# Rounded outputs of a third LSTM class made by a VectorE product instead of a ScalarE copy, with new instruction orders

**Profiler page.** How to read it: one execution, slowest core, us unless ns; L and a number is a source line. 1 busy time by engine, 2 the same in 40 slices (tenths; PEclk the granted TensorE clock), 3 DMA queues, 4 the chain that set the end, 5 groups by cost and what they waited for, 6 DMA issues and landing times.

```text
span 468.7 us, 7638 instructions
## 1 busy us (share of the span) xinstructions
PE 447.3 (95%) x2519; PEld 386.3 (82%) x2519; DVE 371.8 (79%) x928; ACT 355.6 (76%) x730; POOL 101.4 (22%) x158
## 2 busy tenths in 40 slices
PE   8999999999999999999999999999989979999992
PEld 6887887799998887899998888899967669889562
DVE  2578887767885789789895999999938989799656
ACT  4383789977776997887887988788779968897323
POOL 4263232020321301103243000014440005121003
PEclk9999999999999999999999999999999999999997
DMA  7811001301002300000424000003340002210003
GB/s 229 305 46 45 24 0 46 90 2 45 2 24 67 92 1 2 0 1 24 135 69 114 22 1 2 0 2 113 92 125 33 1 1 61 75 47 1 0 0 90
DMA packets 29546, 23.77 MB, mean 51 GB/s; under 512 B 2578, under 2 KB 25620, under 8 KB 29252
## 3 DMA queue, kind: packets, MB, share of 16 engines
q1 hardware_dynamic: 28356, 20.15, 14.0%
q0 software_dynamic: 1152, 3.15, 2.3%
HBM read 15.95 MB, written 7.34 MB: 50 GB/s over the span
## 4 chain that ended last, share of the span: by engine, by line
PE 72%; DVE 13%; ACT 9%; issue 4%; DMA 2%; POOL 1%; ACTq 0%; POOLq 0%; DVEq 0%
PE ps L1070 13%; PE ps L1072 13%; PE ps L1071 13%; PE ps L1150 7%; PE ps L1146 6%; PE ps L1147 6%; ACT gates L605 4%; PE ps L1240 2%; PE ps L1099 2%; PE ps L1083 2%; DMA x_in<-x 2%; PE ps L1260 1%; PE ps L1178 1%; DVE stats L881 1%; PE ps L1090 1%
## 5 line engine op out<-in xcount | busy, mean ns | idle before, releaser
L605 ACT ACTIVATE gates<-ps,lbias 128x256 f32<-128x256 f32 (+3 forms) x312 | 161.0, 569 | 24.4 <-PE ps L1150 20.8
L1070 PE MATMUL ps<-h_t,wl_s 128*128 128x256 f32 (+3 forms) x240 | 81.3, 339 | 1.5 <-DVE h_t L942 1.4
L1071 PE MATMUL ps<-h_t,wl_s 128*128 128x256 f32 (+3 forms) x240 | 78.9, 329 | 0.0
L1072 PE MATMUL ps<-h_t,wl_s 128*128 128x256 f32 (+3 forms) x240 | 78.8, 329 | 0.0
L1146 PE MATMUL ps<-rec,wl_s 128*128 128x256 f32 (+3 forms) x192 | 59.0, 313 | 1.4 <-DVE rec L853 1.4
L1147 PE MATMUL ps<-rec,wl_s 128*128 128x256 f32 (+3 forms) x192 | 58.8, 312 | 0.0
L683 ACT ACTIVATE gates<-cell 128x512 f32<-128x512 f32 (+3 forms) x88 | 45.1, 521 | 10.7 <-DVE cell L836 9.3
L1150 PE MATMUL ps<-rec,wl_s 128*128 128x256 f32 (+3 forms) x192 | 52.7, 315 | 0.2 <-DVE rec L874 0.2
L1070 PEld LDWEIGHTS ps<-h_t,wl_s 128*128 128x128 f32 x240 | 45.5, 190 | 7.6 <-DVE h_t L942 1.9
L1072 PEld LDWEIGHTS ps<-h_t,wl_s 128*128 128x128 f32 x240 | 45.4, 189 | 3.2
L1071 PEld LDWEIGHTS ps<-h_t,wl_s 128*128 128x128 f32 x240 | 45.5, 189 | 2.9
(11 more groups left out here) (196 smaller groups left out, 1040.8 us busy)
## 6 DMA issues: line engine op xcount, KB each, us to landing
x_in<-x SPq DMA_DIRECT2D x16, 256.0 KB, 3.1
res<-x SPq DMA_DIRECT2D x16, 256.0 KB, 3.1
out<-res SPq DMA_DIRECT2D x15, 256.0 KB, 2.6
rows_d<-res SPq DMA_DIRECT2D x12, 256.0 KB, 2.6
res<-adjT SPq DMA_DIRECT2D x4, 256.0 KB, 5.6
gates<-w_ih SPq DMA_DIRECT2D x1, 1024.0 KB, 7.4
gates<-w_hh SPq DMA_DIRECT2D x1, 1024.0 KB, 9.7
res<-consts SPq DMA_DIRECT2D x1, 449.0 KB, 6.8
```

Of the source, the lines that this page charges most:

```text
L605: act.activation(gates[:, s, g, 0:w], gate_bank(p, t, k, i, g)[:, 0:w], ACT.Tanh if g == GG else ACT.Sigmoid, bias=lbias[:, 0, p - 1, g:g ...
L1070: mm(o, l[HI], r[HI], start=start, stop=False)
L1071: mm(o, l[HI], r[LO], start=False, stop=False)
L1072: return mm(o, l[LO], r[HI], start=False, stop=stop)
```

**Timings so far.**

| Stretch of the span | length | TensorE busy | VectorE busy | ScalarE busy |
|---|---|---|---|---|
| whole span | 468.7 us | 447.32 | 371.83 | 355.64 |
| 158 to 270 us | 112 us | 111.68 | 94.72 | 94.06 |
| 270 to 375 us | 105 us | 100.57 | 91.23 | 89.67 |
| 375 to 420 us | 45 us | 41.55 | 39.83 | 37.01 |
| 420 to 468.7 us | 48.7 us | 37.93 | 34.77 | 22.05 |

**Reference program.**

```python
h = relu(einsum('ts,bsh->bth', adj, x @ Wg0 + bg0))       # x: 16 x 512 x 128
h = relu(einsum('ts,bsh->bth', adj, h @ Wg1 + bg1))
for p in range(1, 5):                                     # class p: windows of p tokens
    wins = h[:, :nw * p, :].reshape(B * nw, p, H)
    for t in range(p):                                    # LSTM over the window
        g = wins[:, t] @ Wih.T + hs @ Whh.T + bias        # gates i, f, g, o
        c = sigmoid(f) * c + sigmoid(i) * tanh(g)
        hs = sigmoid(o) * tanh(c)
    h = h.at[:, last token of each window, :].set(hs)
x = layernorm(x + h)
# then graph attention over 256 edges, a residual and a second layernorm
```

**Modification.** Class 3 joins class 4 in the set whose `R` is a VectorE product: gate o times the hyperbolic tangent, written straight into the rounded tile, besides the state's own product. The `R` jobs of class 3 leave ScalarE's order and stand in VectorE's, mostly right behind `S` or ahead of it. The orders of TensorE, ScalarE, VectorE, GpSimd and SyncE, and the PSUM banks, are searched anew; no other code changes.

```diff
-FAST = (4,)
+FAST = (3, 4)
 ...
 ACT_ORDER = """
 ...
-    TC211 g301 R211 TC301 o301 2: U1 0: R301 i300 g300 o300 TC300 2: Z1 0: R300 g311 1: Y3 0: i311 f311 o311 2: Z0
+    R211 i301 o301 g301 g300 i300 TC301 2: U1 0: TC300 2: Z0 1: Y3 3: X0 0: o300 g311 i311 f311 o311 TC311 2: Z1 0:
 ...
 DVE_ORDER = """
 ...
-    Z0 0: S211 C301 D211 S301 2: U1 0: D301 C300 2: Z1 0: S300 1: Y3 0: D300 1: YL3 0: C311 S311 D311 C310 S310 D310
-    C321 S321 D321 C320 C400 S320 R400 S400 D320 D400 2: U3 0: C401 S401 R401 D401 C410 2: U2 0: S410 R410 D410 N0
+    Y3 0: C301 2: Z0 0: C300 R301 S301 D301 1: YL3 0: R300 S300 2: U1 0: D300 C311 2: Z1 0: S311 R311 D311 C310 R310
+    S310 D310 C321 R321 S321 D321 C320 R320 S320 D320 C400 R400 S400 D400 2: U3 0: C401 2: U2 0: S401 R401 D401 C410
 ...
```

More of the change, by code:

```diff
@@ L77 @@
 PE_ORDER = """
[L78 to L92, removed]
@@ L93 @@
-    L301@507 2: O0@1 3: L300@426 2: O1@3 O2@0 O3@5 3: L311@7124 L310@6307 L321@1245 L320@6307 L401@214 N0@5 L400@630
-    N1@7 N2@1 L411@4253 L410@6024 L421@5310 L420@6235 L431@1407 OX2@3 L430@2651 NP1@4 OX1@0 GM0@7265 NP0@1 GM1 GM2
-    GX2 GX1 GX0 GX3 Q0@4 Q1@1 LG@6 SD SC V1@2 OX0@7 OX3@54 V0@1 AB1@2 AB0@6 MW0@1 MW1@2 OE0 O0 OE1 O1 OE2 O2 OE3 O3
+    U0@0 W@12 U1@3 Z0@4 U2@5 Z1@6 Y0@7 U3@0 Z2@1 Y1@2 1: U0@3 0: H0@4 Z3@6 Y2@5 1: U1@7 0: Y3@0 H1@1 H2@2 1: Z0@6 0:
+    P@5 H3@4 1: U2@3 0: E@70 L102@125 L101@461 1: Y0@2 0: L100@461 1: Z1@0 Z2@7 0: L103@543 1: Y1@6 U3@1 0: L200@054
@@ new lines @@
+    L201@351 2: U0@0 1: Z3@4 0: LN@3 L210@1570 1: Y2@6 0: L211@1257 2: U1@0 1: Y3@3 0: L301@261 2: Z0@5 0: L300@472
+    2: U2@1 0: L311@6745 2: Z1@3 0: L310@2706 L321@4532 L320@7065 L400@432 L401@076 2: U3@5 0: N2@3 N0@6 L410@7420
+    L411@5147 L420@2065 N1@4 L421@1702 L430@5647 L431@1206 1: H2@3 H0@4 0: N3@5 1: H1@7 H3@2 2: Y0@1 Y1@6 1:
+    L100@035 2: Z2@4 1: L101@720 L102@135 2: Z3@7 1: L200@623 2: Y3@1 1: L103@705 3: U1@6 0: GX1@2 GX3@0 1: L201@354
+    0: GX2@7 GX0@1 1: L210@5324 L211@0532 0: Q0@4 Q1@7 1: L301@601 3: Z1@3 0: SC@5 3: U3@4 0: V1@0 3: U0@7 1:
@@ new lines @@
+    L311@2163 L300@541 0: AB1@2 AB0@6 2: Y2@3 0: V0@4 1: L321@5146 L310@1354 0: MW1@7 MW0@6 1: L400@023 L320@1540 0:
+    O0@3 3: Z0@2 0: O3@7 O1@6 1: L401@514 0: O2@0 1: L410@3461 3: U2@5 1: L411@0374 L420@1630 N0@7 L421@4163 N1@7
+    L430@0431 N2@6 L431@0734 2: H1@1 1: N3@2 2: H2@0 H0@7 H3@3 3: Y0@4 Y1@6 2: L100@215 L102@073 L101@241 L103@560
+    L200@724 3: Z2@3 Z3@1 1: GX3@6 2: L201@527 1: GX0@0 GX1@4 3: Y3@1 1: GX2@5 2: L210@2703 L211@7260 1: Q0@3 2:
+    L301@527 1: Q1@4 3: Y2@6 2: L300@025 1: SC@3 2: L311@7405 1: V1@2 V0@7 2: L310@3401 1: AB0@7 AB1@3 2: L321@0152
@@ new lines @@
+    1: MW1@4 MW0@7 2: L320@6013 1: O2@5 2: L401@240 L400@761 1: O0@3 O3@5 O1@2 2: L410@0476 L411@1204 L420@7632 N2@1
+    L421@4056 L430@7320 N1@1 L431@4536 N0@2 3: H3@7 2: N3@0 3: H1@4 H2@5 H0@1 L102@362 L100@074 L101@513 L103@620
+    L201@745 2: GX2@1 GX3@6 GX1@3 GX0@2 3: L200@047 2: Q1@6 Q0@3 V0@1 V1@4 SC@2 3: L210@0763 L211@5412 2: AB1@6
+    AB0@0 MW0@3 MW1@7 3: L301@412 2: O0@6 3: L300@057 2: O1@3 3: L311@4126 2: O2@0 3: L310@5742 2: O3@3 3: L321@1605
+    L320@7423 L401@610 N0@5 L400@472 N1@3 N2@1 L411@6507 L410@2456 L421@0715 L420@4270 L431@1653 OX2@7 L430@4206
@@ L96 @@
+    OX0@5 NP1@1 GM0@3420 NP0@6 GM1 GM2 GX2 GX1 GX0 GX3 Q0@1 Q1@6 LG@2 SD SC V1@4 V0@3 OX3@01 OX1@6 AB0@4 AB1@2 MW0@3
+    MW1@4 OE1 O1 OE0 O0 OE2 O2 OE3 O3
 """
 ACT_ORDER = """
-    X0 CA0 CA1 CA2 CA3 X1 U0 W X2 U1 X3 Z0 1: X0 0: U2 Z1 Y0 1: X1 0: U3 Y1 LW H0 Z3 Z2 1: U0 X2 0: Y3 Y2 1: U1 X3
-    0: H1 1: Z1 0: H2 1: Z0 0: H3 1: U2 2: X0 0: i100 g100 i101 g101 o100 o101 i102 g102 o102 TC102 TC100 TC101 R100
-    o103 R101 i103 g103 R102 i200 1: U3 0: TC103 g201 R103 i201 o201 g200 o200 TC200 2: X2 0: R200 TC201 2: U0 0:
@@ L101 @@
-    R201 2: X1 1: Y0 Z2 0: g210 i210 1: Y1 0: f210 o210 LN TC210 1: Y2 0: g211 R210 i211 f211 o211 i301 1: Z3 0:
-    TC211 g301 R211 TC301 o301 2: U1 0: R301 i300 g300 o300 TC300 2: Z1 0: R300 g311 1: Y3 0: i311 f311 o311 2: Z0
-    0: g310 TC311 i310 R311 o310 f310 2: X3 0: TC310 3: X0 0: R310 i321 g321 f321 o321 TC321 R321 g320 i320 f320
-    o320 g400 i400 TC320 TC400 o400 R320 2: U3 0: g401 i401 o401 TC401 g410 f410 i410 2: U2 0: o410 TC410 i411 f411
-    g411 o411 3: X1 0: TC411 f420 g420 o420 i420 i421 TC420 g421 o421 f421 i430 TC421 f430 o430 A0 g431 i431 f431
@@ L106 @@
[L106 to L125, removed]
@@ L126 @@
-    o320 g401 o401 i401 TC320 g400 TC401 R320 i400 o400 2: F3 3: TC400 g411 i411 f411 o411 TC411 g410 i410 f410 A0
-    g421 i421 f421 TC410 o410 o421 TC421 XH0 A2 f420 g420 i420 o420 XH2 i431 TC420 g431 f431 o431 A1 TC431 XH1 i430
-    g430 f430 o430 TC430 HP1 HP0 GX2 GX0 Q0 Q1 V1 SC V0 MW0 MW1 F0 F1 F3
+    X0 CA0 CA1 CA2 CA3 X1 U0 W X2 U1 X3 Z0 1: X0 0: U2 Z1 Y0 U3 1: X1 0: LW Z2 1: X2 U0 0: Y1 H0 Z3 1: X3 0: Y2 1:
+    U1 0: H1 Y3 H2 H3 1: Z0 2: X0 1: U2 0: i102 g102 i101 g101 o101 o102 i100 g100 o100 TC100 1: Z1 0: i103 g103
@@ new lines @@
+    R100 TC101 TC102 o103 R102 R101 TC103 1: U3 0: g200 R103 i200 o200 i201 o201 g201 TC200 TC201 R200 2: X2 U0 1:
+    Z2 2: X1 1: Y0 Y1 0: i210 g210 R201 f210 o210 LN 1: Y2 0: g211 TC210 i211 f211 1: Z3 0: o211 TC211 R210 2: X3 0:
+    R211 i301 o301 g301 g300 i300 TC301 2: U1 0: TC300 2: Z0 1: Y3 3: X0 0: o300 g311 i311 f311 o311 TC311 2: Z1 0:
+    i310 g310 f310 o310 TC310 g321 i321 f321 o321 TC321 g320 i320 f320 o320 g400 TC320 o401 g401 i400 o400 TC400 2:
+    U3 0: i401 2: U2 0: TC401 g410 i410 f410 o410 TC410 i411 f411 g411 o411 3: X1 0: g420 TC411 i420 o420 f420 TC420
@@ new lines @@
+    g421 i421 o421 f421 g430 TC421 f430 i430 o430 A0 g431 TC430 i431 o431 f431 A2 1: H2 0: TC431 A1 1: H0 H1 H3 0:
+    A3 2: Y0 1: i100 g100 2: Y1 1: o100 i101 TC100 g101 R100 g102 TC101 i102 2: Z3 1: TC102 o101 o102 i200 R101 g200
+    g103 o200 TC200 R102 o103 2: Z2 1: R200 i103 2: Y3 0: GX1 1: g201 i201 o201 TC103 0: GX3 1: TC201 3: X3 1: R201
+    i210 R103 g210 f210 o210 0: GX2 1: TC210 3: U1 0: GX0 1: i211 R210 f211 g211 0: Q0 Q1 1: TC211 g301 o211 o301
+    i301 3: Z1 1: TC301 R211 3: U3 0: SC 3: X2 U0 1: g311 i311 f311 o311 g300 i300 TC311 o300 TC300 0: V0 2: Y2 1:
@@ new lines @@
+    g321 i321 f321 o321 0: V1 1: TC321 g310 i310 f310 o310 TC310 0: MW1 1: i400 o400 g400 0: MW0 1: TC400 g320 i320
+    f320 o320 TC320 o401 g401 i401 0: F0 1: i410 g410 TC401 o410 f410 0: F1 1: TC410 0: F2 1: g411 i411 f411 o411
+    TC411 i420 g420 f420 0: F3 1: o420 i421 TC420 o421 g421 f421 i430 TC421 f430 g430 o430 3: Z0 U2 1: i431 g431
+    f431 TC430 TC431 o431 A0 2: H1 1: A1 A2 2: H2 1: A3 2: H0 H3 3: Y0 2: i100 g100 3: Y1 2: o100 TC100 i102 g102
+    R100 i101 g101 o102 TC102 o101 g103 TC101 i103 R102 R101 g200 i200 o103 TC103 o200 TC200 3: Z3 2: i201 g201 R200
@@ new lines @@
+    1: GX0 2: o201 TC201 1: GX3 2: R103 R201 3: Z2 2: g210 i210 f210 o210 TC210 1: GX2 GX1 2: R210 g211 i211 f211
+    o211 TC211 g301 i301 R211 1: Q0 2: TC301 1: Q1 2: o301 i300 o300 g300 3: Y3 Y2 2: TC300 i311 g311 f311 1: SC V0
+    2: i310 f310 o310 TC311 o311 1: V1 2: g310 i321 g321 f321 TC310 1: MW1 2: TC321 1: MW0 2: o321 g320 i320 f320
+    o320 TC320 i401 o401 g401 i400 g400 o400 TC400 TC401 1: F2 2: i410 g410 f410 o410 g411 TC410 i411 o411 f411 1:
+    F1 2: TC411 1: F0 2: g420 i420 f420 o420 g421 TC420 i421 f421 1: F3 2: g430 TC421 o421 f430 i430 o430 i431 g431
@@ new lines @@
+    f431 A2 TC430 TC431 o431 A1 3: H3 H1 2: A0 A3 3: H2 H0 i102 g102 o102 i100 TC102 g100 o100 i101 TC100 g101 R102
+    i103 R100 o101 g103 TC101 o103 g201 i201 2: GX3 GX1 GX0 GX2 3: TC103 g200 R101 i200 2: Q1 3: o200 2: Q0 3: TC200
+    TC201 o201 R200 2: V1 3: R103 R201 2: V0 SC 3: f210 i210 o210 g210 g211 f211 o211 TC210 i211 R210 2: MW1 3:
+    TC211 2: MW0 3: R211 i301 g301 o301 TC301 i300 g300 o300 TC300 i311 f311 g311 o311 2: F0 3: i310 g310 TC311 f310
+    o310 2: F1 F2 3: TC310 g321 i321 f321 o321 TC321 g320 i320 f320 o320 g401 i401 TC320 o401 TC401 g400 o400 i400
@@ L129 @@
+    2: F3 3: TC400 g411 i411 f411 o411 TC411 A0 f410 g410 i410 g421 i421 f421 o410 TC410 o421 TC421 XH0 A2 f420 i420
+    g420 o420 XH2 g431 TC420 f431 i431 o431 A1 TC431 XH1 i430 g430 f430 o430 TC430 HP1 HP0 GX2 GX0 Q0 Q1 V1 SC V0
+    MW0 MW1 F1 F0 F3
 """
 DVE_ORDER = """
-    CA0 CA1 CA2 CA3 U0 W Z0 U1 Z1 Y0 U2 YL0 Y1 Z2 U3 YL1 Z3 LW Y3 Y2 H0 YL3 YL2 1: U1 U0 0: KEYS 1: Z1 0: H1 1: Z0
-    0: H2 P H3 E 1: Y0 0: C100 C101 C102 1: U2 0: S100 S101 S102 D100 D101 C103 D102 EA 1: U3 0: S103 1: Z2 0: D103
@@ L133 @@
-    1: Y1 0: C200 C201 S200 1: Z3 0: D200 S201 2: U0 0: D201 1: YL0 0: C210 1: Y2 YL1 0: S210 1: YL2 0: D210 C211 2:
-    Z0 0: S211 C301 D211 S301 2: U1 0: D301 C300 2: Z1 0: S300 1: Y3 0: D300 1: YL3 0: C311 S311 D311 C310 S310 D310
-    C321 S321 D321 C320 C400 S320 R400 S400 D320 D400 2: U3 0: C401 S401 R401 D401 C410 2: U2 0: S410 R410 D410 N0
-    C411 ST0 S411 R411 D411 C420 N1 R420 S420 D420 C421 N2 R421 S421 D421 ST2 ST1 C431 C430 S431 S430 1: H2 H0 0: N3
```

(52 more changed lines are left out.)

**Estimate beforehand.** The prediction took TensorE to bound the kernel nearly everywhere. From 470.74 us it took 0.7 us of waits, giving 470.0 us, and returned 0.2 us for VectorE: 470.2 us, range 467.6 to 472.6 us.

**Outcome.** The edit cost 1.1% of the run time.

The changed kernel took 476.38 us (median of four runs, 475.04 to 476.61) against 470.83 us for the kernel before: a ratio of 1.0112, 95% interval 1.0099 to 1.0124. It is 5.5 us slower, above the range that was forecast and on the other side of it. The profiled execution took 476.61 us.

What follows compares the result with a forecast made beforehand.

Steps and rivals of the forecast that it cites:

- The waits that name a state of class 3 go, 0.7 us.: Between 270 and 420 us, TensorE waits naming a class-3 state, directly or through its ScalarE copy, vanish: 0.4 and 0.3 us.
- the stretch from 270 to 420 us: The only part whose waits were held shortenable; TensorE idles 4.4 us from 270 to 375 us, 3.4 us from 375 to 420.
- TensorE has other work to fill those gaps: Nearly all of the shorter tangent-to-output path was held to be off the path, since other batches' work fills TensorE's gaps.
- VectorE gives back 0.2 us.: In the last two groups VectorE is already the fuller helper at class 3's steps, so 0.2 us of gain is lost.
- The strongest way to slower: Added products overfill VectorE in the last two groups, delaying cell updates and class-four states; TensorE loses 0.8 us each: 472.3 us.
- The new orders move other waits by a microsecond or two either way.: Newly searched orders can shift other waits by a microsecond or two, faster or slower; this made up most of the range.

**Why the prediction was wrong.**

The kernel became 5.5 us slower (ratio 1.0112) for two causes that were measured apart: VectorE's added work, and the newly searched orders. Four kernels with class 3's rounded outputs made by VectorE show it, in the orders of the kernel before and in the new ones, with the state's own class-3 product whole and cut to one column, the rest of the state left out (times over that of the kernel before):

| Orders | state's product whole | cut to one column |
|---|---|---|
| of the kernel before | 1.0071 | 1.0007 |
| new | 1.0112 | 1.0069 |

The cut takes 7.5 to 7.8 us of work from VectorE. It gave back 3.0 us in the orders before, where nothing of the loss was left (interval 0.9997 to 1.0016), and 2.0 us in the new ones. The new orders cost 1.9 us with the product whole and 2.9 us with it cut. So each cause is worth 2 to 3 us of the loss.

- **"The waits that name a state of class 3 go, 0.7 us."** This failed first. It read two waits of TensorE, 0.4 us for a low part (state less its rounded value) from VectorE and 0.3 us for a copy from ScalarE, as waits for class 3. Both stand before products of class 3's first step, and that step's inputs are states of classes 1 and 2, which the change does not touch. The wait of 0.3 us also stands at 90.65 us, outside the stretch from 270 to 420 us in which the forecast looked for gains. Both waits stood unchanged, 0.4 and 0.3 us, in the old orders with the products and less VectorE work; in the changed kernel they were 0.4 and 1.0 us. A shorter path from tangent to rounded output gained nothing: with the copies gone and VectorE hardly busier than before (374.1 against 371.8 us), the kernel took 1.0007 times the time before. The forecast's own remark that TensorE has other work to fill those gaps was the reason to expect no gain.

- **"VectorE gives back 0.2 us."** This is the term that was mis-sized: 0.2 us forecast, 3.0 us measured in the orders of the kernel before (1.0071 less 1.0007) and 2.0 us in the new ones. The rows of the trace had shown VectorE with 9.58 and 9.71 us busy out of ten where class 3's steps stand. With so little idle time, each added product moves what stands behind it: in the orders of the kernel before, two added products of about 0.43 us from start to start stood ahead of the second group's softmax, and its weights came 1.05 us later, 298.21 instead of 297.16 us (0.2 us of it was there before them). TensorE's wait for them grew from 1.09 to 1.93 us.

- **The low clock, which the forecast did not have.** After this wait, 1.39 us in the changed kernel, TensorE's granted clock fell to the lower of its two levels (1.2 instead of 2.4 GHz) for some 3 us: 0.51 from 300.7 to 304 us, with products of 0.49 us that take 0.32 us at the upper level. Six filler products in the wait kept the clock up and took the ratio from 1.0112 to 1.0089, about 1.1 us, with intervals that overlap. Together with the wait itself this is what less VectorE work gave back in the new orders: the softmax wait fell from 1.39 to 0.72 us, the low clock went, and 2.0 us came back.

- **The strongest way to slower.** Added products that overfill VectorE were named as this way, and that half was right; it was priced too low, at 472.3 us, and what they delay was another thing. TensorE's waits for class-four states did not grow: 0.73 and 0.15 us before, 0.39, 0.26 and 0.18 us in the changed kernel. It waited for the softmax and, in the orders of the kernel before, 0.70 us for a class-3 low part in the last group, a wait that is gone with VectorE's work cut. Put ahead of the next cell update, with two of the 24 copies given back to ScalarE, that low part was in time, but part of the wait turned up at the next step and the time stayed (1.0048 against 1.0050). With VectorE relieved, the same move was worth nothing either (1.0003 against 1.0007).

- **"The new orders move other waits by a microsecond or two either way."** They cost 1.9 to 2.9 us, at the end of that band or beyond it. With VectorE's work cut, four waits of TensorE are together 3.0 us longer in the new orders than in the old: 1.04 instead of 0.28 us at 90 us and 0.79 us instead of none at 174 us, both for outputs of classes 1 and 2, and 0.82 and 0.61 us instead of none in the last group, for low parts of class 3 (0.74 and 0.62 us in the changed kernel). Other waits differ both ways, and no kernel moved single jobs of the new orders, so which places cost the time is read from the traces and not shown by a run. ScalarE copies put into the new orders gave 480.14 us, with new waits for the low parts behind them. The new orders do better with the products than with these copies, and with the products they are still slower than the old ones (1.0112 against 1.0071, intervals apart).

The Trainium skill, Perfetto Trace Analysis, Optimization Strategies, says to work on the engines that hold TensorE up. The trace agrees: 12.2 us of work were put on VectorE (384.0 against 371.83 us), whose softmax and low parts TensorE waits for, and relieving it by 7.5 us (381.6 to 374.1 us) gave back the whole loss in the old orders.

**What to carry to other kernels.**

VectorE had 3 to 4% idle time in the stretches that counted here, and no room for one more job: each job moves the queue behind it, so look for what stands behind in the order (here a softmax), not only at the job's own chain. Before a wait is booked as a gain, name the job that waits and follow its inputs; a wait at a line that names a state is not yet a wait for the state that the change makes faster. And when a change brings new orders, time the change in the old orders too, and take the load alone out of both: the four times separate the two causes, which the slower kernel's trace by itself does not.

**What the runs showed of the hardware.**

TensorE's granted clock fell to the lower level behind waits of 1.39 and 1.93 us at one place, and did not behind waits of 1.08, 1.09, 1.10, 1.19 and 0.72 us at the same place, nor when filler stood in it. Length alone does not decide: waits of 1.43 and 1.47 us later in the span, at 346.7 and 380.3 us of the kernel before, left the clock up. What TensorE had done around them was not varied, so the difference stays open. Whether the clock fell in every run of those two kernels is not shown; only the profiled execution of each was traced.
